# Behind the attention: outputs' turns moved to the odd steps between the input products, and the passage to those steps reordered

## The chip, the cores and the metric

The kernel runs on all 8 cores of one Trainium2 chip. Each core computes one image of the batch with the same program, and no core waits for another. The time is the device time in microseconds (us) of the slowest core.

## The reference

One image is 64 x 64 tokens of 256 channels. A layer norm, an attention over all 4,096 tokens (queries, keys, values of 32 channels) and an output projection are added to the tokens; then the tokens go, normed again, through a gated recurrence over the whole sequence, whose state is handed from token to token.

```python
q, k, v = (relu(ln(x) @ W + b) for W, b in ((Wq, bq), (Wk, bk), (Wv, bv)))
x = x + relu(softmax(q @ k.T) @ v @ Wo + bo)          # 4096 tokens, 256 channels
t = ln(x)
for n in range(4096):                                 # h, c: 256 channels
    i, o = sigmoid(t[n] @ U_i + b_i + h @ V_i), sigmoid(t[n] @ U_o + b_o + h @ V_o)
    g = tanh(t[n] @ U_c + b_c + h @ V_c)
    c = h * c + i * g
    h = o * tanh(c)
    out[n] = x[n] + h
```

## The kernel before

The sequence is cut into 64 segments of 64 tokens that advance side by side, each after 48 steps of warm-up, so there are 112 steps of 64 columns. A tile of the attention is 128 tokens, which is two steps of all segments; there are 32 tiles. Tile a is attended in slots (a, 0) to (a, 7), one for each 512 keys. Each engine has its list of work by slot, written by hand, and semaphores alone order the engines. The recurrence runs three tiles behind the attention; steps 0 to 57 (`KEPT` is 58) lie in the slots, and steps 58 to 111 come after them, in the part that the change touches.

A step on TensorE (PE) is the state products, the high parts of h and then the low ones, for gates i and g (24 matmuls of 64 columns), and `output_products` for gate o (12 matmuls). Their results are added in PSUM to input products that PE put there ahead of time: for each pair of steps 24 matmuls of 128 columns for i and g (`inputs_ig`) and 12 for o (`inputs_o`). ScalarE (ACT) takes the tanh of i and g (L988, in halves L1001), of o (`output_gate`, L1011) and of the cell (L1015, in halves L1006). VectorE (DVE) forms the cell and h. With h the next step can begin. `inputs_o` writes the one bank that `output_gate` reads, and waits for it (`o_act`) in the odd step.

From step `FREE` on the two halves of the 256 channels are handled one after the other (`halved_products`, `halved_step`), so that the first is ready earlier; before it whole steps are run (`state_products`, `first_hidden`). FREE is 62. At the step FREE - 1 DVE also waits for its last result and raises three semaphores of the second half.

From step `FIRST_OUT` (60) on, `outputs_after(n)` says which tile of outputs is due behind step n: one at each step from 60 to 70, and then one at each even step from 72 on. PE turns the hidden state with two transposes (`turn_hidden`, L1352), DVE adds x (`output`, L767), and SyncE (SP) stores the tile in two DMAs. Output 31 comes behind the last step, and after it DVE compares two states (L823 on) and makes a flag that every engine reads.

The input products of the next pair of steps stand at the end of PE's list of a step, behind the turn:

```python
                for o in outputs_after(n):
                    turn_hidden(o, o)
                ...
                elif n % PER == 0 and more:
                    inputs_ig(t + 1, range(0, EARLY))       # even step, EARLY is 17
                elif more:
                    inputs_ig(t + 1, range(EARLY, IG))      # odd step, the other 7
                    inputs_o(t + 1)
```

The passage: the last attention tile (31) is mixed (L1179, L1187, the latter after GpSimd's, that is POOL's, `probs_lo`, L420), copied, turned (`turn_mix`), projected (`project_out`, L1202) and added to x. Tiles 30 and 31 are normed (L976, behind three small instructions of POOL), turned (`turn_tokens`, L1208) and split into `l_hi` (`token_high`, ACT) and `l_lo` (`token_low`, DVE), and only then can their input products begin. All of these share the bank `misc`.

Of the kernel before, what the change touches and what calls it, by code (L numbers as in the profile page):

```python
# [7 lines left out]
def metaformer_layer(nc, x, Wq, bq, Wk, bk, Wv, bv, Wo, bo,  # L8
# [39 lines left out]
    EPS_C, EPS_T = 1e-6, 1e-5  # L48
    LAG = 3
    KEPT = PER * (TILES - LAG)  # L50
    FREE = KEPT + 4
    FIRST_OUT = KEPT + 2


    HIGH_LAG, MIX_LAG = 2, 2
# [17 lines left out]
    with ctx:  # L73
# [181 lines left out]
        def outputs_after(n):  # L255

            newest = (n - WARM - 2) // PER
            if n < FIRST_OUT:
                return ()
            return (n - FIRST_OUT,) if n - FIRST_OUT <= newest else (newest,) * (n % PER == 0)  # L260

        def kept_step(n):
            return n < KEPT
# [1 line left out]
        def z_part(n, g):  # L265
            return z_step[n % 2][:, g * S:(g + 1) * S]
# [7 lines left out]

        def z_hidden(n):
            return z_part(n, 1).rearrange("p (k b) -> p k b", b=SEGS)

        def output_tile(o):
            return (WARM // PER + o) % TILES
# [161 lines left out]
        def _(dve):  # L441
# [195 lines left out]

            def row_sums(a):
                dve.wait_ge(projected, a + 1)
                V.reciprocal(rsum[:, :], misc[:, 0:1]).then_inc(rsum_ready, 1)  # L640

            def attended_added(a):
                dve.wait_ge(attended, a + 1)
# [8 lines left out]

            def token_low(a):
                dve.wait_ge(l_hi_done, a + 1)
                V.scalar_tensor_tensor(l_lo[:, :, a * P:(a + 1) * P], misc[:, 0:C].rearrange("p (k n) -> p k n", k=KC), token_shift[:, :],
                                       l_hi[:, :, a * P:(a + 1) * P], ALU.add, ALU.subtract).then_inc(l_lo_done, 1)


# [14 lines left out]
            def cell_state(sig, n, kept=False):  # L673
                input_gate(sig, n, kept)
                cell_sum(sig, n, kept)
# [77 lines left out]
            def first_hidden(n):  # L753

                two_h = h_all[:, :, n % L, :]
                dve.wait_ge(first.c_act, n + 1)
                V.scalar_tensor_tensor(two_h, t_o[:, :, :], 1.0, t_c[:, :, :], ALU.add, ALU.mult).then_inc(first.h_hi_ready, 1)
                dve.wait_ge(first.h_hi_ready, n + 2)
                V.tensor_tensor(h_lo[:, :, :], two_h, state_top(n), ALU.subtract).then_inc(first.h_lo_ready, 1)
                V.scalar_tensor_tensor(hc[:, :, :], two_h, 0.5, two_c[:, :, :], ALU.mult, ALU.mult).then_inc(first.hc_ready, 1)  # L760
# [34 lines left out]
                    recurrence_setup(u, c)  # L795
            kept_hidden(KEPT - 1)
            kept_low(KEPT - 1)
            token_low(TILES - 2)
            for n in range(KEPT, STEPS):
                if n >= FREE:  # L800
                    halved_step(n)
                else:
                    cell_state(first, n)
                    first_hidden(n)
                if n == FREE - 1:
                    dve.wait_ge(first.hc_ready, FREE + 1)
                    for state_ready in (second.hc_ready, second.h_lo_ready, second.h_hi_ready):
                        dve.sem_inc(state_ready, 1)
                if n == KEPT:
                    row_sums(TILES - 1)  # L810
                    attended_added(TILES - 1)
                    token_stats(TILES - 1)
                for o in outputs_after(n):
                    output(o, o)
                if n == KEPT + 2:
                    token_low(TILES - 1)
# [56 lines left out]
        def _(act):  # L873
# [89 lines left out]

            def copy_turned(a):
                act.wait_ge(mix_turned, a + 1)
                A.activation(mix_t[:, :], misc[0:2 * VW, 0:P], ACT.Copy).then_inc(mix_ready, 1)

            def attended_scaled(a):
                act.wait_ge(rsum_ready, a + 1)
                wait(act, t_ready, a)  # L970
                A.activation(attn[:, :], misc[:, 1:C + 1], ACT.Relu, scale=rsum[:, :]).then_inc(attended, 1)

            def token_norm(a):
                act.wait_ge(l_rstd_ready, 3 * (a + 1))
# [2 lines left out]

            def token_high(a):
                act.wait_ge(l_turned, a + 1)
                A.activation(l_hi[:, :, a * P:(a + 1) * P], misc[:, 0:C].rearrange("p (k n) -> p k n", k=KC),  # L980
                             ACT.Identity, bias=token_shift[:, :]).then_inc(l_hi_done, 1)


# [60 lines left out]
            for u in range(TILES):  # L1044
                for c in range(CHUNKS):
                    slot(u, c)
            cell_tanh(first, KEPT - 1, True)
            token_norm(TILES - 2)
            token_high(TILES - 2)
            copy_mix(TILES - 1)  # L1050
            for n in range(KEPT, STEPS):
                pair = ((0, first, n + 1), (1, second, n - FREE + 1)) if n >= FREE else ()
                if n < FREE:
                    gates(first, n, n // PER % 2)
                for k, sig, count in pair:
                    gates_half(k, sig, n, count)
                if n == KEPT:
                    copy_turned(TILES - 1)
                output_gate(first, n)
                for k, sig, count in pair:  # L1060
                    tanh_half(k, sig, count)
                if n < FREE:
                    cell_tanh(first, n)
                if n == KEPT:
                    attended_scaled(TILES - 1)
                if n == KEPT + 1:
                    token_norm(TILES - 1)
                if n == KEPT + 2:
                    token_high(TILES - 1)
# [20 lines left out]
        def _(pe):  # L1090
# [99 lines left out]

            def turn_mix(a):
                pe.wait_ge(mix_copied, a + 1)
                misc_free(mix_ready, a + 1)
                E.transpose(misc[0:2 * VW, 0:P], mix_q[:, :], ident[:, :]).then_inc(mix_turned, 1)

            def project_out(a):
                pe.wait_ge(mix_ready, a + 1)
                misc_free(attended, a + 1)
                if a == 0:
                    pe.wait_ge(wo_loaded, 3 * 16)  # L1200
                    pe.wait_ge(wo_ready, 2)
                E.matmul(misc[:, 0:C + 1], mix_t[:, :], Wo_x[:, :], start=True, stop=True).then_inc(projected, 1)  # L1202

            def turn_tokens(a):
                pe.wait_ge(l_normed, a + 1)
                misc_free(l_lo_done, a + 1)
                for c in range(KC):
                    last = E.transpose(misc[:, c * P:(c + 1) * P], l_n[:, c * P:(c + 1) * P], ident[:, :])  # L1208
                last.then_inc(l_turned, 1)


# [135 lines left out]
            def turn_hidden(n, o):  # L1347

                a = output_tile(o)
                wait(pe, y_ready, n - 1)  # L1350
                for c in range(KC):
                    last = E.transpose(score_ps[n % 2][:, c * P:(c + 1) * P],  # L1352
                                       h_all[:, c, PER * a:PER * (a + 1), :].rearrange("p t b -> p (t b)"), ident[:, :])
                last.then_inc(h_turned, 1)

            def slot(u, c):
# [23 lines left out]
                    mix_high(*divmod(CHUNKS * u + c - HIGH_LAG, CHUNKS))  # L1380
                if CHUNKS * u + c >= MIX_LAG:
                    mix_low(*divmod(CHUNKS * u + c - MIX_LAG, CHUNKS))
                if (u, c) == (TILES - 1, CHUNKS - 1):
                    inputs_ig(KEPT // PER)
                if (u, c) == (0, 2):
                    turn_tops(misc, l_peaks, 2)
                if (u, c) == (0, 3):
# [51 lines left out]
            for u in range(TILES):  # L1439
                for c in range(CHUNKS):  # L1440
                    slot(u, c)
            EARLY = 3 * PRODUCTS - 1
            turn_tokens(TILES - 2)
            for c in range(CHUNKS - HIGH_LAG, CHUNKS):
                mix_high(TILES - 1, c)
            for c in range(CHUNKS - MIX_LAG, CHUNKS):
                mix_low(TILES - 1, c)
            inputs_o(KEPT // PER)
            for n in range(KEPT, STEPS):
                t = n // PER  # L1450
                more = t + 1 < STEPS // PER
                if n >= FREE:
                    halved_products(n, t % 2)
                else:
                    state_products(first, n, t % 2, state_top(n - 1))
                if n == KEPT:
                    turn_mix(TILES - 1)
                if n == FREE:
                    inputs_o(t)
                output_products(first, n, t % 2, state_top(n - 1))  # L1460
                if n == KEPT:
                    project_out(TILES - 1)
                for o in outputs_after(n):
                    turn_hidden(o, o)
                if n == FREE - 2:
                    turn_tokens(TILES - 1)
                elif n == FREE - 1:
                    inputs_ig(t + 1)
                elif n % PER == 0 and more:
                    inputs_ig(t + 1, range(0, EARLY))  # L1470
                elif more:
                    inputs_ig(t + 1, range(EARLY, IG))
                    inputs_o(t + 1)
            pe.wait_ge(first.h_hi_ready, STEPS + 1)
            pe.wait_ge(second.h_hi_ready, STEPS - FREE + 1)
# [56 lines left out]
```

## Time and profile before

| | us |
|---|---|
| median of 3 runs | 543.69 (543.64 to 544.54) |
| the profiled execution | 543.94 |
| its span, first to last instruction, slowest core | 542.1 |
| spans of the 8 cores | 539.9 to 542.1 |
| PE busy in the span | 495.7 (91%) |
| DVE busy | 445.9 (82%) |
| ACT busy | 361.0 (67%) |
| POOL busy | 339.8 (63%) |

The span is 1.84 us short of the profiled execution's own time. All rows are of core 0, one of three cores with a span of 542.1 us. A row of the timeline gives the start, the duration, the engine, the line and the operation. Matmuls are pipelined: 0.19 or 0.22 us is the duration of one, while the distance of two starts is much shorter.

### The profile page before, as it was taken

How to read it: one execution, taken by the hardware profiler on the slowest of the kernel's cores; microseconds unless marked ns; L12 is line 12 of the kernel's file. 1: busy time of each engine (PE TensorE's matmuls, PEld its weight loads, DVE VectorE, ACT ScalarE, POOL GpSimd, SP SyncE). 2: the span in 40 equal slices, each digit the busy share in tenths (PEclk: the TensorE clock that was granted, in tenths of full speed). 3: DMA queues.
4: the chain of work that ended last, by engine and by line, in shares of the span. 5: the costliest groups of instructions: out<-in, count | busy, mean ns of one | idle time of the engine just before them, and what ended most of it. 6: DMA issues, size and time to landing. Idle time of an engine off the chain costs nothing.

```text
span 542.1 us, 26675 instructions; the slowest of 8 cores (539.9 to 542.1 us)
## 1 busy us (share of the span) xinstructions
PE 495.7 (91%) x11046; PEld 436.6 (81%) x11046; DVE 445.9 (82%) x1676; ACT 361.0 (67%) x974; POOL 339.8 (63%) x409
## 2 busy tenths in 40 slices
PE   0598967899999999999999999999988999999993
PEld 0365545788988988898898898889987999999992
DVE  2896488799899989989989998999956887777775
ACT  0799648777777777777777777777774555555552
POOL 4365679989988988998998898899881000000000
PEclk9999979999999999999999999999999999999997
DMA  5930000000000000000000000000000221111111
GB/s 118 220 103 2 1 1 2 2 4 4 3 4 4 3 4 4 3 4 3 4 4 4 2 5 3 4 5 2 4 4 12 55 50 33 33 32 33 33 33 32
DMA packets 11919, 11.89 MB, mean 22 GB/s; under 512 B 2000, under 2 KB 11796, under 8 KB 11796
## 3 DMA queue, kind: packets, MB, share of 16 engines
q1 hardware_dynamic: 11358, 10.07, 7.9%
q8 instruction: 89, 1.46, 1.1%
q14 instruction: 34, 0.28, 0.2%
q10 hardware_dynamic: 438, 0.08, 0.1%
HBM read 5.95 MB, written 4.19 MB: 19 GB/s over the span
## 4 chain that ended last, share of the span: by engine, by line
PE 77%; POOL 6%; DVE 5%; ACT 5%; issue 4%; DMA 1%; SPq 0%; DVEq 0%; POOLq 0%; ACTq 0%
PE bank L1255 11%; PE bank L1240 10%; PE bank L1233 10%; PE bank L1168 9%; PE bank L1155 9%; PE bank L1309 6%; PE bank L1179 5%; PE bank L1187 4%; POOL probs_lo L420 3%; PE bank L1337 3%; PE bank L1202 2%; PE bank L1096 2%; DMA bias_rows<-in_L_conv_bq_dram 1%; PE bank L1208 1%; ACT g_n L929 1%
## 5 line engine op out<-in xcount | busy, mean ns | idle before, releaser
L420 POOL TENSOR_TENSOR probs_lo<-probs 128x512 f16<-128x512 f32 x256 | 262.7, 1052 | 27.6 <-ACT probs L958 15.9
L558 DVE TENSOR_REDUCE chunk_max<-bank 128x1 f32<-128x512 f32 x256 | 173.6, 680 | 8.6 <-PE bank L1155 7.6
L958 ACT ACTIVATE probs<-bank 128x512 f32<-128x512 f32 x256 | 151.5, 594 | 7.6 <-PE bank L1168 6.1
L1168 PE MATMUL bank<-queries,keys 128*128 128x128 f16 x1024 | 99.5, 220 | 1.1 <-ACT queries L952 0.8
L1155 PE MATMUL bank<-keys,queries 128*128 128x512 f16 x256 | 98.4, 385 | 2.0 <-DVE chunk_max L558 2.0
L1255 PE MATMUL bank<-l_hi,U_hi 128*128 128x64 f16 x696 | 79.2, 193 | 0.0
L1255 PE MATMUL bank<-l_lo,U_hi 128*128 128x64 f16 x696 | 79.2, 193 | 0.0
L1255 PE MATMUL bank<-l_hi,U_lo 128*128 128x64 f16 x696 | 79.2, 193 | 0.0
L1255 PEld LDWEIGHTS bank<-l_lo,U_hi 128*128 128x128 f16 x696 | 62.6, 98 | 19.8
L1179 PE MATMUL bank<-vals,probs 128*128 128x66 f16 x1024 | 74.7, 195 | 1.8 <-ACT mix_q L962 1.8
L1255 PEld LDWEIGHTS bank<-l_hi,U_hi 128*128 128x128 f16 x696 | 64.5, 98 | 0.8
L1187 PE MATMUL bank<-vals,probs_lo 128*128 128x33 f16 x1024 | 64.9, 178 | 0.2 <-POOL probs_lo L420 0.2
L1255 PEld LDWEIGHTS bank<-l_hi,U_lo 128*128 128x128 f16 x696 | 62.6, 98 | 0.0
L1168 PEld LDWEIGHTS bank<-queries,keys 128*128 128x128 f16 x1024 | 60.4, 97 | 2.7 <-ACT queries L952 1.6
L1233 PE MATMUL bank<-l_hi,U_hi 128*128 128x128 f16 x324 | 58.3, 220 | 0.0
L1233 PE MATMUL bank<-l_lo,U_hi 128*128 128x128 f16 x324 | 58.1, 219 | 0.0
L1233 PE MATMUL bank<-l_hi,U_lo 128*128 128x128 f16 x324 | 58.1, 219 | 0.0
L1001 ACT ACTIVATE t_all<-bank 128x128 f32<-128x128 f32 x100 | 25.6, 277 | 47.8 <-PE bank L1309 47.8
L1179 PEld LDWEIGHTS bank<-vals,probs 128*128 128x128 bf16 x1024 | 52.8, 99 | 5.1 <-ACT mix_q L962 2.4
L1240 PE MATMUL bank<-h_hi,V_hi 128*128 128x64 f16 x696 | 48.4, 193 | 0.0
L1240 PE MATMUL bank<-h_hi,V_lo 128*128 128x64 f16 x696 | 48.4, 193 | 0.0
L1240 PEld LDWEIGHTS bank<-h_hi,V_lo 128*128 128x128 f16 x696 | 44.8, 98 | 3.2
(219 smaller groups left out, 1433.3 us busy)
## 6 DMA issues: line engine op xcount, KB each, us to landing
x_all<-in_x_dram SPq DMA_DIRECT2D x16, 256.0 KB, 7.4
out_dram<-y_out SPq DMA_DIRECT2D x64, 64.0 KB, 2.1
V_raw<-in_L_ffn_V_i_dram SPq DMA_DIRECT2D x1, 256.0 KB
U_raw<-in_L_ffn_U_i_dram SPq DMA_DIRECT2D x1, 256.0 KB
V_raw<-in_L_ffn_V_c_dram SPq DMA_DIRECT2D x1, 256.0 KB
U_raw<-in_L_ffn_U_c_dram SPq DMA_DIRECT2D x1, 256.0 KB
V_raw<-in_L_ffn_V_o_dram SPq DMA_DIRECT2D x1, 256.0 KB
U_raw<-in_L_ffn_U_o_dram SPq DMA_DIRECT2D x1, 256.0 KB
```

What stands on the lines that cost most here:

```text
L420: pool.tensor_tensor(probs_lo[:, k % PARTS, :], probs[:, k % FULL, :], probs_top[:, k % FULL, :], ALU.subtract).then_inc(low_done, 1)
L558: V.tensor_reduce(chunk_max[:, c:c + 1], peak_bank(u, c)[:, :], AX.X, ALU.max).then_inc(peak_read, 1)
L958: A.activation(probs[:, k % FULL, :], score_ps[k % 2][:, :], ACT.Exp, bias=LN_SHIFT, scale=score_scale).then_inc(exp_done, 1)
L1001: A.activation(t_ig[:, :].rearrange("p (g k b) -> p g k b", g=2, k=KC)[:, :, k, :], z.rearrange("p (g b) -> p g b", g=2), ACT.Tanh, scale= ...
L1155: E.matmul(peak_bank(u, c)[:, :], queries[:, u * P:(u + 1) * P], keys[:, c * CH:(c + 1) * CH], start=True, stop=True).then_inc(peak_scored, 1)
L1168: last = E.matmul(score_ps[c % 2][:, j * P:(j + 1) * P], keys[:, c * CH + j * P:c * CH + (j + 1) * P], queries[:, u * P:(u + 1) * P], star ...
L1179: E.matmul(mix_ps[:, 0:2 * VW], probs_top[:, k % FULL, part], vals[:, t, :], start=t == 0, stop=False, skip_group_check=True)
L1187: last = E.matmul(mix_ps[:, 0:VW], probs_lo[:, k % PARTS, part], vals[:, t, 0:VW], start=False, stop=t == TILES - 1, skip_group_check=True)
L1233: E.matmul(area, a, b, start=k in (0, IG) or halved and k == PRODUCTS, stop=False, skip_group_check=True)
L1240: return E.matmul(z_step[n % 2][:, j * SEGS:(j + 1) * SEGS], w[:, c, j * P:(j + 1) * P], h[:, c, :], start=False, stop=False, skip_group_c ...
L1255: E.matmul(z_step[n % 2][:, j * SEGS:(j + 1) * SEGS], a, b, start=k == 0, stop=False, skip_group_check=True)
L1309: return E.matmul(half_area(m, j)[:, n % PER, :], w[:, c, j * P:(j + 1) * P], h[:, c, :], start=False, stop=False, skip_group_check=True)
```

## The change

In the steady part the outputs from the fourteenth on are turned in the odd steps, between the input products of i and g and those of o; the split of the 24 products goes from 17 in the even and 7 in the odd step to 21 and 3. Outputs begin at step 62, not 60. Halved steps begin at 60, not 62.

In the passage the input products of tile 29 leave slot (31, 7) and stand between and behind the last mixing products; `turn_mix` moves ahead of step 58 and `project_out` ahead of its output products; `turn_tokens(30)` goes behind step 58 and no longer ahead of the last mixing products. Tile 31 gets a bank of its own, `score_ps[1]`, for its turns. ACT's and DVE's lists follow.

```diff
-    FREE = KEPT + 4
-    FIRST_OUT = KEPT + 2
+    FREE = KEPT + 2
+    FIRST_OUT = KEPT + 4
@@ outputs_after
-            return (n - FIRST_OUT,) if n - FIRST_OUT <= newest else (newest,) * (n % PER == 0)
+            return (n - FIRST_OUT,) if n - FIRST_OUT <= newest else (newest,) * (n % PER == 1 and n - FIRST_OUT > newest + 1)
+        def token_bank(a):
+            return score_ps[1] if a == TILES - 1 else misc
@@ DVE
-            token_low(TILES - 2)
             for n in range(KEPT, STEPS):
...
                     cell_state(first, n)
+                    if n == KEPT:
+                        row_sums(TILES - 1)
                     first_hidden(n)
...
                 if n == KEPT:
-                    row_sums(TILES - 1)
                     attended_added(TILES - 1)
+                    token_low(TILES - 2)
                     token_stats(TILES - 1)
@@ ACT
             cell_tanh(first, KEPT - 1, True)
+            copy_mix(TILES - 1)
+            copy_turned(TILES - 1)
             token_norm(TILES - 2)
-            token_high(TILES - 2)
-            copy_mix(TILES - 1)
...
-                if n == KEPT:
-                    copy_turned(TILES - 1)
                 output_gate(first, n)
...
                 if n == KEPT:
                     attended_scaled(TILES - 1)
+                    token_high(TILES - 2)
@@ PE, turn_hidden
+                if n == 1:
+                    pe.wait_ge(l_lo_done, TILES)
@@ PE, slot
-                if (u, c) == (TILES - 1, CHUNKS - 1):
-                    inputs_ig(KEPT // PER)
@@ PE, behind the slots
-            EARLY = 3 * PRODUCTS - 1
-            turn_tokens(TILES - 2)
-            for c in range(CHUNKS - HIGH_LAG, CHUNKS):
-                mix_high(TILES - 1, c)
-            for c in range(CHUNKS - MIX_LAG, CHUNKS):
-                mix_low(TILES - 1, c)
-            inputs_o(KEPT // PER)
+            EARLY = 3 * PRODUCTS + 3
+            mix_high(TILES - 1, CHUNKS - 2)
+            mix_low(TILES - 1, CHUNKS - 2)
+            mix_high(TILES - 1, CHUNKS - 1)
+            inputs_ig(KEPT // PER, range(0, 10))
+            mix_low(TILES - 1, CHUNKS - 1)
+            inputs_ig(KEPT // PER, range(10, IG))
+            turn_mix(TILES - 1)
             for n in range(KEPT, STEPS):
...
                 if n == KEPT:
-                    turn_mix(TILES - 1)
-                if n == FREE:
+                    project_out(TILES - 1)
+                if n in (KEPT, FREE):
                     inputs_o(t)
                 output_products(first, n, t % 2, state_top(n - 1))
                 if n == KEPT:
-                    project_out(TILES - 1)
+                    turn_tokens(TILES - 2)
+                rest = n % PER == 1 and more and n > FREE + 1
+                if rest:
+                    inputs_ig(t + 1, range(EARLY, IG))
                 for o in outputs_after(n):
                     turn_hidden(o, o)
-                if n == FREE - 2:
+                if n == FREE:
                     turn_tokens(TILES - 1)
                 elif n == FREE - 1:
                     inputs_ig(t + 1)
+                elif n == FREE + 1:
+                    inputs_ig(t + 1)
+                    inputs_o(t + 1)
+                elif n == KEPT:
+                    pass
                 elif n % PER == 0 and more:
                     inputs_ig(t + 1, range(0, EARLY))
-                elif more:
-                    inputs_ig(t + 1, range(EARLY, IG))
+                elif rest:
                     inputs_o(t + 1)
```

## Rows read from the trace of the kernel before

**Rows 1.** The page's head and its chain that ended last, by engine.

```profile
span 542.1 us, 26675 instructions; the slowest of 8 cores (539.9 to 542.1 us)
...
PE 77%; POOL 6%; DVE 5%; ACT 5%; issue 4%; DMA 1%; ACTq 0%; DVEq 0%; POOLq 0%
```

**Rows 2.** Windows: stretch, its length, busy us (instructions) by engine, granted clock, DMA.

```profile
402.45:406.98 4.53, 2.90 (x61) 2.72 (x58) 2.19 (x8) 1.91 (x6) 2.25 (x5) 1.00 0.03 5
406.98:422.07 15.09, 12.74 (x283) 11.79 (x281) 9.01 (x37) 6.19 (x21) 1.46 (x3) 1.00 0.08 19
422.07:529.55 107.48, 107.43 (x2596) 103.96 (x2594) 86.00 (x498) 56.00 (x235) 0.00 (x0) 1.00 0.15 37
529.55:542.10 12.55, 3.51 (x80) 2.65 (x77) 5.99 (x33) 2.38 (x10) 0.00 (x0) 0.75 0.12 31
```

**Rows 3.** Timeline of PE, one pair of steps, 470.4 to 475.1.

```profile
470.45 0.19 PE L1309 MATMUL bank<-h_all,V_lo 128*128 128x64 bf16 x1
...
471.51 0.41 PE L1352 MATMUL bank<-ident,h_all 128*128 128x128 f32 x2
...
471.76 0.22 PE L1233 MATMUL bank<-l_hi,U_hi 128*128 128x128 f16 x1
...
472.71 0.19 PE L1309 MATMUL bank<-h_all,V_lo 128*128 128x64 bf16 x1
...
473.78 0.22 PE L1233 MATMUL bank<-l_hi,U_lo 128*128 128x128 f16 x1
...
474.12 0.22 PE L1233 MATMUL bank<-l_hi,U_lo 128*128 128x128 f16 x1
474.31 0.23 PE L1233 MATMUL bank<-l_hi,U_hi 128*128 128x128 f16 x1
...
474.99 0.19 PE L1309 MATMUL bank<-h_all,V_lo 128*128 128x64 bf16 x1
```

**Rows 4.** Timeline of ACT in the odd step of rows 3.

```profile
473.98 0.28 ACT L1011 ACTIVATE t_all<-bank 128x128 f32<-128x128 f32 x1
474.33 0.40 ACT L1006 ACTIVATE t_c<-two_c 128x64 f32<-128x64 f32 x2
```

**Rows 5.** Timeline of PE, starts of steps 63 and 64.

```profile
422.07 0.19 PE L1309 MATMUL bank<-h_all,V_lo 128*128 128x64 bf16 x1
...
424.45 0.19 PE L1309 MATMUL bank<-h_all,V_lo 128*128 128x64 bf16 x1
```

**Rows 6.** Timeline of PE (starts of steps 110, 111) and DVE at the end.

```profile
529.55 0.19 PE L1309 MATMUL bank<-h_all,V_lo 128*128 128x64 bf16 x1
...
531.74 0.20 PE L1309 MATMUL bank<-h_all,V_lo 128*128 128x64 bf16 x1 [0.70 <-DVE h_all L704]
...
534.57 0.42 DVE L767 SCALAR_TENSOR_TENSOR y_out<-bank,x_all 128x256 f32<-128x256 f32 x1
534.91 0.28 DVE L823 TENSOR_TENSOR gaps<-h_all,warm_h 128x126 f32<-128x126 f32 x1
```

**Rows 7.** Timelines of POOL, DVE, PE and ACT in the passage.

```profile
401.53 2.03 POOL L420 TENSOR_TENSOR probs_lo<-probs 128x512 f16<-128x512 f32 x2
...
403.81 0.29 DVE L738 SCALAR_TENSOR_TENSOR h_hi<-t_all,bank 128x128 f16<-128x128 f32 x1 [0.35 <-ACT bank L1015]
...
408.56 0.46 PE L1202 MATMUL bank<-Wo_x,mix_t 66*128 66x257 f32 x1 [0.26 <-ACT mix_t L966]
...
410.02 0.19 PE L1292 MATMUL bank<-h_all,V_lo 128*128 128x64 bf16 x1
...
412.42 0.31 ACT L1015 ACTIVATE t_c<-two_c 128x128 f32<-128x128 f32 x1 [0.85 <-DVE two_c L670]
...
413.11 0.20 PE L1292 MATMUL bank<-h_all,V_lo 128*128 128x64 bf16 x1 [0.64 <-DVE h_all L757]
...
418.60 0.20 PE L1309 MATMUL bank<-h_all,V_lo 128*128 128x64 bf16 x1
...
419.38 0.20 PE L1309 MATMUL bank<-h_all,V_lo 128*128 128x64 bf16 x1 [0.36 <-DVEq L808]
```

More of the change, by code:

```diff
@@ L639, in row_sums @@
                 dve.wait_ge(projected, a + 1)
-                V.reciprocal(rsum[:, :], misc[:, 0:1]).then_inc(rsum_ready, 1)
+                V.reciprocal(rsum[:, :], token_bank(a)[:, 0:1]).then_inc(rsum_ready, 1)
             def attended_added(a):
@@ L654, in token_low @@
                 dve.wait_ge(l_hi_done, a + 1)
-                V.scalar_tensor_tensor(l_lo[:, :, a * P:(a + 1) * P], misc[:, 0:C].rearrange("p (k n) -> p k n", k=KC), token_shift[:, :],
+                V.scalar_tensor_tensor(l_lo[:, :, a * P:(a + 1) * P], token_bank(a)[:, 0:C].rearrange("p (k n) -> p k n", k=KC), token_shift[:, :],
                                        l_hi[:, :, a * P:(a + 1) * P], ALU.add, ALU.subtract).then_inc(l_lo_done, 1)
@@ L965, in copy_turned @@
                 act.wait_ge(mix_turned, a + 1)
-                A.activation(mix_t[:, :], misc[0:2 * VW, 0:P], ACT.Copy).then_inc(mix_ready, 1)
+                A.activation(mix_t[:, :], token_bank(a)[0:2 * VW, 0:P], ACT.Copy).then_inc(mix_ready, 1)
             def attended_scaled(a):
@@ L970, in attended_scaled @@
                 wait(act, t_ready, a)
-                A.activation(attn[:, :], misc[:, 1:C + 1], ACT.Relu, scale=rsum[:, :]).then_inc(attended, 1)
+                A.activation(attn[:, :], token_bank(a)[:, 1:C + 1], ACT.Relu, scale=rsum[:, :]).then_inc(attended, 1)
             def token_norm(a):
@@ L979, in token_high @@
                 act.wait_ge(l_turned, a + 1)
-                A.activation(l_hi[:, :, a * P:(a + 1) * P], misc[:, 0:C].rearrange("p (k n) -> p k n", k=KC),
+                A.activation(l_hi[:, :, a * P:(a + 1) * P], token_bank(a)[:, 0:C].rearrange("p (k n) -> p k n", k=KC),
                              ACT.Identity, bias=token_shift[:, :]).then_inc(l_hi_done, 1)
@@ L1192, in turn_mix @@
                 pe.wait_ge(mix_copied, a + 1)
-                misc_free(mix_ready, a + 1)
-                E.transpose(misc[0:2 * VW, 0:P], mix_q[:, :], ident[:, :]).then_inc(mix_turned, 1)
+                if a == TILES - 1:
+                    pe.wait_ge(exp_done, CHUNKS * TILES)
+                else:
+                    misc_free(mix_ready, a + 1)
+                E.transpose(token_bank(a)[0:2 * VW, 0:P], mix_q[:, :], ident[:, :]).then_inc(mix_turned, 1)
             def project_out(a):
                 pe.wait_ge(mix_ready, a + 1)
-                misc_free(attended, a + 1)
+                if a < TILES - 1:
+                    misc_free(attended, a + 1)
                 if a == 0:
@@ L1201, in project_out @@
                     pe.wait_ge(wo_ready, 2)
-                E.matmul(misc[:, 0:C + 1], mix_t[:, :], Wo_x[:, :], start=True, stop=True).then_inc(projected, 1)
+                E.matmul(token_bank(a)[:, 0:C + 1], mix_t[:, :], Wo_x[:, :], start=True, stop=True).then_inc(projected, 1)
             def turn_tokens(a):
                 pe.wait_ge(l_normed, a + 1)
-                misc_free(l_lo_done, a + 1)
+                if a == TILES - 1:
+                    pe.wait_ge(attended, a + 1)
+                else:
+                    misc_free(l_lo_done, a + 1)
                 for c in range(KC):
-                    last = E.transpose(misc[:, c * P:(c + 1) * P], l_n[:, c * P:(c + 1) * P], ident[:, :])
+                    last = E.transpose(token_bank(a)[:, c * P:(c + 1) * P], l_n[:, c * P:(c + 1) * P], ident[:, :])
                 last.then_inc(l_turned, 1)
```

## The prediction

> **What bounds the kernel now.** I read the page first, then the windows behind the attention, then the timeline of PE step by step, and ACT's and DVE's beside it where PE stood still. The page says that PE has 77% of the chain that ended last [rows 1]. The windows cut the part that the change touches in four [rows 2]. From step 63 to step 110, 107.48 us, PE is busy for 107.43: it never runs dry. From step 58 to 63 it is busy for 12.74 of 15.09 us, and ahead of step 58 for 2.90 of 4.53. So the steady part is bound by PE's list, and the passage by waits. The granted clock is 1.00 in all three.
>
> "Busy" hides one thing, which only the starts show. In an odd step PE's matmuls start at 474.12 and 474.31, where input products otherwise start 0.056 apart (17 take 471.76 to 472.71, 0.95 us) [rows 3]. That is a stall of 0.13: `inputs_o` waits for the tanh of gate o, which starts at 473.98 and lasts 0.28 [rows 4]. The o products are thus free at 1.60 us after the step's start at 472.71, whatever PE did before. In step 63, which has a turn as well, PE arrives later than that and doesn't stall: 2.38 us [rows 5] against 2.28, so a turn that costs 0.25 (471.51 to 471.76) added only 0.10.
>
> The other floor is the recurrence itself. Step 110 has no input products behind it, PE stands 0.70 before step 111, and the step takes 2.19 us [rows 6]. Even steps take 2.265 and odd ones 2.28 [rows 3], so it lies just under PE's list.
>
> **Steady part, steps 63 to 109.** All counts of instructions stay; only their places change.
> - An even step without a turn: 2.265 - 0.25 + 4 x 0.056 = 2.24. It stays over the floor of 2.19.
> - An even step with a turn (64 to 74): 2.265 + 4 x 0.056 = 2.49.
> - An odd step: 1.07 of step products (472.71 to 473.78), 3 products 0.17, a turn 0.25, which makes 1.49; then PE waits to 1.60, and 12 products take 0.68 (474.31 to 474.99): 2.28, as now [rows 3]. Step 75 has no turn and only a longer stall: 2.28 too.
>
> 24 odd steps x 2.28 + 6 x 2.49 + 17 x 2.24 = 107.74, against 107.48 now [rows 2]: **+0.26**. The new order fills the stall (0.42 of cover instead of 0.39) hardly better than the old; what the 17 lighter even steps win (0.43), the turns in the even steps up to 74 lose, as the odd steps with a turn no longer get the stall as a discount.
>
> One term hangs on what a moved product costs. The row says 0.056. The Trainium skill, page "TensorE: Matmul & The Clock Gate", section "Back-to-back issue gap", gives about 81 ns for each matmul of 128 columns in a stream of weight loads and matmuls; by that an even step would gain 0.10 more than I count, 2.3 us over 23 steps. The trace disagrees with it here (0.056), and the sum goes by the trace.
>
> **The end.** Output 30 now comes behind step 111, so on DVE it stands ahead of output 31 and the comparison of states. One output takes DVE 0.34 until the next instruction starts (534.57 to 534.91) [rows 6]: **+0.34**. The store of 31 moves along with it.
>
> **The passage.** h of step 57 is there at 403.81 + 0.29 = 404.10, yet step 58 begins at 406.98, because PE stands in `turn_tokens(30)`, which is fed by POOL's norm, which queues behind POOL's last `probs_lo` (to 403.56) [rows 2, 7]. Afterwards PE has from 402.45: three groups of four mixing products (0.12 each, an estimate from the 36 step products that take 1.07, 0.03 each [rows 3]), 10 input products to 403.37, the wait for POOL to 403.6, one more group, 14 products, 0.78, and `turn_mix`, 0.11. Step 58 starts at about 404.62: **2.36 earlier**.
> - Step 58: state products 0.71, `project_out` 0.51 (0.46 is one of its two matmuls with its drain) [rows 7], `inputs_o` 0.67, output products 0.35, so the o products end at 406.86, later than the cell's values. That is the new wait: in ACT's list `cell_tanh` stands behind `output_gate`, which starts 0.20 after PE's last one (473.98 against 473.78) [rows 3, 4]; the tanh of the cell follows 0.18 later (my estimate: two operations of ACT of 0.28 overlap by a third), and from its start to the next step it is 0.69 (412.42 to 413.11) [rows 7]. Step 59 starts at 407.93: 3.31 against 3.04 now (406.98 to 410.02).
> - Step 59: DVE has tile 31's addition and statistics and now also `token_low(30)` ahead of the gates, but the row sum is done earlier. By my count DVE's addition, `token_low` and statistics then end 1.8 after the step's start, where they end now too (without `token_low`, but held until the row sum and the scaling behind h). So I take the same 3.1 as now (410.02 to 413.11) [rows 7]. PE waits with `inputs_ig(30)` for `token_low(30)` until about 409.3, needs 24 x 0.056 = 1.34, and is through by 410.6. Step 60 at 411.03.
> - Step 60 is now the first halved one. It inherits step 62's stall, 0.78 from the start to the second half (418.60 to 419.38) [rows 7], then 0.47 of products, 0.67 of `inputs_o`, 0.35, and 0.20 + 0.18 + 0.57 as before (474.33 is 1.62 after its step's start, the floor is 2.19): 3.22. Step 61 at 414.25.
> - Step 61: 1.07 + 36 x 0.056 = 3.09; `l_lo` of tile 31 comes at about 415.25 (behind the last of DVE's halved step 60, which ends 0.6 after step 61's start, and some 0.4 long), just before PE asks for it at 415.32. Step 62: 2.49. Step 63 at 419.83.
>
> Now it is 15.09 from step 58 to 63 [rows 2], then 15.21. So the 2.36 are kept but for 0.12: **-2.24**. What hides the parts costed at nothing: the transposes of tiles 30 and 31 lie in PE's waits of steps 58 and 60; if `l_lo` of tile 31 were 0.3 late, PE would lose 0.3.
>
> **Sum.** -2.24 + 0.26 + 0.34 = -1.64. The profiled execution would go from 543.94 to 542.30, and the median, which is 0.25 under it, from 543.69 to 542.05. I take 542.0. Unknown are step 58's and 59's lengths (each 0.3 either way: 2.8 and 3.6 bound step 58, by whether the tanh of the cell waits for gate o at all) and the odd step's stall, between none (the floor, 2.19) and the whole turn uncovered (2.53).
>
> **Rivals.**
> - *The passage gives little.* Several lists meet in steps 58 to 61; one that is late by 0.5 to 1.2 us, above all the chain addition, statistics, norm, turn, `l_lo` of tile 31, which now has one whole step less before its products are wanted, stops PE at `inputs_ig(31)`. For it: the margin there is 0.07. Against it: the chain as a whole starts 2.4 earlier. 542.6 to 543.4, within 0.2% for most of it. Chance 0.18.
> - *The turns cost odd steps more (slower than before).* If PE, coming out of two fp32 transposes, is not ready at 1.60, or the tanh of gate o comes later, every one of 24 odd steps grows. Loss and gain are even at 0.07 a step, and at 0.11 it is slower by 0.2%. With the whole turn uncovered, 0.25 a step: 548. For it: nothing in the trace has a turn directly ahead of `inputs_o`. Against it: a product starts 0.25 after a turn in both kinds of step. Chance 0.08.
> - *The stall goes altogether*, as gate o's tanh comes 0.1 earlier: odd steps fall to the floor of 2.19, 24 x 0.09 = 2.2, 539.9. Against it: nothing on ACT's list in a halved step changes. Chance 0.04.
> - *A moved product costs more than 0.056*, because its weight load isn't hidden in a longer run; 23 even steps with four more at 0.1 instead of 0.056 would take 4.0 more: 546. Against it: 17 in a row show no such thing. That is the case towards which the skill's 81 ns points. Chance 0.02.
> - The forecast itself, 541.3 to 542.6: chance 0.68.
>
> **The numbers.** A measurement of this kernel can tell about 0.2%, 1.09 us. Faster than 542.6: the forecast and the third rival, 0.72. Within: the first, 0.18. Slower: 0.10. The range for 8 in 10 reaches from 541.2 to 543.3, which takes in the forecast and the most of the first rival.
>
> **What would show it.** In the profile after, step 58 starts near 404.6, step 63 near 419.8, step 110 near 527.6, and two L767 stand in a row at the end of DVE. An odd step is 2.28 long with PE starts 0.1 or more apart ahead of the o products, an even one 2.24. Wrong is the prediction if step 58 is held by anything but PE's own list, if PE has an idle row ahead of `inputs_ig(30)` or `(31)` that lasts beyond the next h, or if an odd step isn't 2.28.

## The result and the profile after

The changed kernel takes 542.62 us (median of 15 runs, 541.77 to 544.25) against 543.86 us for the kernel before beside it. Now and then an execution falls into a slower state of the chip (here one of 15 of the kernel before, 595.98 us), and all medians and ratios of this document leave such executions out. The ratio is 0.998, with a 95% interval from 0.9972 to 0.9988: 1.1 us less, between 0.65 and 1.5 (the medians are 1.24 apart). The forecast was 542.0 and 1.64 less. So the direction held and the range held, but the gain is smaller than forecast. It lies on the 0.2% that I had called the limit of what can be told from no change, and the median lies 0.02 above the band that I had given to the forecast itself (541.3 to 542.6).

Lines of code have moved: of the rows below, L1303 and L1320 are the state products of a whole and of a halved step (L1292 and L1309 before), L1244 the input products (L1233), L1365 the turns (L1352), L1016 the tanh of gate o (L1011), L1020 and L1011 that of the cell (L1015, in halves L1006), L771 the outputs (L767) and L828 the comparison (L823).

The page's head and the chain that ended last of the profiled execution (541.77 us, the shortest of the 15) answer to [rows 1]; PE's share of the chain has grown from 77 to 81%, POOL's has fallen from 6 to 4.

```profile
span 540.0 us, 26691 instructions; the slowest of 8 cores (538.4 to 540.0 us)
...
PE 81%; DVE 5%; ACT 5%; POOL 4%; issue 3%; DMA 1%; ACTq 0%; DVEq 0%; POOLq 0%
```

The two slowest cores are not the same one, and cores differ by some 2 us in when they reach step 57 (399.1 to 401.5 before, 399.0 to 400.8 after), and from run to run. So the spans are no measure of the change. Lengths from step 57 to 110 are: in these two kernels they agree between cores within 0.2 us. The windows of core 3 after, from step 57's products to step 58's, to step 63's, to step 110's and to the end (columns as in [rows 2]):

```profile
400.87:404.56 3.69, 3.65 (x97) 3.46 (x95) 2.29 (x11) 1.66 (x5) 3.51 (x5) 1.00 0.01 2
404.56:419.70 15.14, 13.33 (x296) 12.30 (x293) 9.35 (x49) 7.66 (x27) 1.72 (x4) 1.00 0.01 3
419.70:527.82 108.12, 107.87 (x2596) 102.51 (x2594) 86.53 (x499) 56.16 (x235) 0.00 (x0) 1.00 0.16 39
527.82:540.00 12.18, 3.40 (x80) 2.64 (x77) 6.24 (x34) 2.38 (x10) 0.00 (x0) 0.81 0.14 36
```

Before, the first stretch was this, on core 0; the other three are in [rows 2]:

```profile
400.94:406.98 6.04, 4.41 (x110) 4.23 (x108) 3.09 (x13) 2.70 (x7) 3.76 (x6) 1.00 0.02 4
```

PE was busy for 4.41 of 6.04 us and now for 3.65 of 3.69: its wait ahead of step 58 is gone. From step 58 to 63 it takes 15.14 us against 15.09, and from 63 to 110 108.12 against 107.48.

PE's timeline of one odd and one even step after, and ACT's gate o in the odd one, answer to [rows 3, 4]:

```profile
471.08 0.19 PE L1320 MATMUL bank<-h_all,V_lo 128*128 128x64 bf16 x1
...
472.15 0.22 PE L1244 MATMUL bank<-l_hi,U_hi 128*128 128x128 f16 x1
...
472.32 0.39 PE L1365 MATMUL bank<-ident,h_all 128*128 128x128 f32 x2
...
472.69 0.23 PE L1244 MATMUL bank<-l_hi,U_hi 128*128 128x128 f16 x1
...
473.37 0.19 PE L1320 MATMUL bank<-h_all,V_lo 128*128 128x64 bf16 x1
...
474.43 0.22 PE L1244 MATMUL bank<-l_hi,U_hi 128*128 128x128 f16 x1
...
475.61 0.19 PE L1320 MATMUL bank<-h_all,V_lo 128*128 128x64 bf16 x1
```

```profile
472.35 0.28 ACT L1016 ACTIVATE t_all<-bank 128x128 f32<-128x128 f32 x1
```

The odd step (from 471.08) is 2.29 us long. Its turn starts at 472.32 and the products of o at 472.69, 0.37 later, where a turn that is followed by ready work takes 0.25: the remaining 0.12 is the old stall, at 1.61 after the step's start (1.60 before). The even step is 2.24 long. Both are as forecast.

The starts of steps 58 to 63 on PE (the brackets name PE's idle time and its releaser), and the two tanh of step 58 on ACT, answer to [rows 7]:

```profile
404.56 0.19 PE L1303 MATMUL bank<-h_hi,V_lo 128*128 128x64 f16 x1
...
407.85 0.20 PE L1303 MATMUL bank<-h_all,V_lo 128*128 128x64 bf16 x1 [0.64 <-DVE h_all L761]
...
410.89 0.20 PE L1320 MATMUL bank<-h_all,V_lo 128*128 128x64 bf16 x1 [0.27 <-DVE h_all L761]
...
414.11 0.20 PE L1320 MATMUL bank<-h_all,V_lo 128*128 128x64 bf16 x1 [0.52 <-DVE h_all L708]
...
417.21 0.19 PE L1320 MATMUL bank<-h_all,V_lo 128*128 128x64 bf16 x1
...
419.70 0.19 PE L1320 MATMUL bank<-h_all,V_lo 128*128 128x64 bf16 x1
```

```profile
407.00 0.28 ACT L1016 ACTIVATE t_all<-bank 128x128 f32<-128x128 f32 x1 [1.16 <-PE bank L1348]
407.17 0.30 ACT L1020 ACTIVATE t_c<-two_c 128x128 f32<-128x128 f32 x1
```

Step lengths are 3.29, 3.04, 3.22, 3.10 and 2.49 (forecast 3.31, 3.10, 3.22, 3.09, 2.49). In step 58, ACT stands 1.16 us for gate o, and the tanh of the cell goes right behind it.

The end on DVE, which answers to the last two of [rows 6], and the start of step 111 on PE ahead of it: two outputs, and the comparison 0.66 behind the first.

```profile
530.01 0.20 PE L1320 MATMUL bank<-h_all,V_lo 128*128 128x64 bf16 x1 [0.96 <-DVE h_all L708]
...
532.75 0.75 DVE L771 SCALAR_TENSOR_TENSOR y_out<-bank,x_all 128x256 f32<-128x256 f32 x2
533.41 0.28 DVE L828 TENSOR_TENSOR gaps<-h_all,warm_h 128x126 f32<-128x126 f32 x1
```

### The profile page after: what moved, and what is told of

Its sections match the earlier page's. It is cut to its first block, busy times and chain, and to the rows that moved or that the text cites. A ratio compares the mean times of both kernels' runs of the same rounds, so it can differ in the third digit from the quotient of the medians.

```text
span 540.0 us, 26691 instructions; the slowest of 8 cores (538.4 to 540.0 us)
## 1 busy us (share of the span) xinstructions
PE 496.3 (92%) x11046; PEld 435.1 (81%) x11046; DVE 446.3 (83%) x1686; ACT 361.8 (67%) x978; POOL 340.1 (63%) x409
## 4 chain that ended last, share of the span: by engine, by line
PE 81%; DVE 5%; ACT 5%; POOL 4%; issue 3%; DMA 1%; ACTq 0%; DVEq 0%; POOLq 0%
PE bank L1266 11%; PE bank L1251 11%; PE bank L1244 10%; PE bank L1172 10%; PE bank L1159 9%; PE bank L1320 7%; PE bank L1183 6%; PE bank L1191 4%; PE bank L1348 3%; PE bank L1210 3%; PE bank L1100 2%; POOL probs_lo L424 2%; PE bank L1365 1%; ACT g_n L934 1%; PE bank L1219 1%
## 5 line engine op out<-in xcount | busy, mean ns | idle before, releaser
L1006 ACT ACTIVATE t_all<-bank 128x128 f32<-128x128 f32 x104 | 26.7, 278 | 48.8 <-PE bank L1320 48.8
L1244 PE MATMUL bank<-l_hi,U_hi 128*128 128x128 f16 x324 | 58.5, 220 | 0.2 <-ACT t_all L1016 0.2
L1244 PE MATMUL bank<-l_hi,U_lo 128*128 128x128 f16 x324 | 58.3, 219 | 0.0
L1244 PE MATMUL bank<-l_lo,U_hi 128*128 128x128 f16 x324 | 58.2, 219 | 0.0
```

The source lines that it names most:

```text
L1006: A.activation(t_ig[:, :].rearrange("p (g k b) -> p g k b", g=2, k=KC)[:, :, k, :], z.rearrange("p (g b) -> p g b", g=2), ACT.Tanh, scale= ...
L1244: E.matmul(area, a, b, start=k in (0, IG) or halved and k == PRODUCTS, stop=False, skip_group_check=True)
```

## The experiments

For each run I took, on all 8 cores, the starts of the weight loads that open steps 57 and 110; the table has the mean length between them and from step 110 to the end of the span. The ratios are to runs of the kernel before beside them. Within one kernel the lengths to step 110 agree between cores within 0.2 us (but for e10), while the tails behind it scatter between cores by 0.4 to 0.7 us.

| kernel | 57 to 110, us | 110 to end, us | time, us | ratio (95%) |
|---|---|---|---|---|
| before | 128.61 | 12.27 | 543.86 | |
| changed | 126.90 | 12.44 | 542.62 | 0.998 (0.9972 to 0.9988) |
| e1 passage only | 126.26 | 12.13 | 541.35 | 0.9948 (0.9934 to 0.9961) |
| e2 steady part only | 128.84 | 12.51 | 544.27 | 1.0016 (1.0003 to 1.0029) |
| e3 changed, again | 126.94 | 12.52 | 542.55 | 0.9978 (0.9969 to 0.9988) |
| e4 split 19 and 5 | 125.43 | 12.46 | 540.77 | 0.9946 (0.9933 to 0.996) |
| e5 split 17 and 7 | 126.11 | 12.48 | 541.09, one run | |
| e6 split 24 and 0 | 130.98 | 12.53 | 546.95, one run | |
| e7 projection behind | 126.45 | 12.62 | 541.79 | 0.9969 (0.9956 to 0.9981) |
| e8 output 30 at 110 | 126.91 | 12.18 | 542.66 | 0.9974 (0.9964 to 0.9985) |
| e9 e4, e7 and e8 | 124.98 | 12.21 | 540.16 | 0.9929 (0.9915 to 0.9943) |
| e10 tokens first | 129.94 | 12.44 | 545.86 | 1.0033 (1.0021 to 1.0045) |

**e1: the passage alone.** The changed kernel with the steady part of before.

```diff
-            EARLY = 3 * PRODUCTS + 3
+            EARLY = 3 * PRODUCTS - 1
-            ... else (newest,) * (n % PER == 1 and n - FIRST_OUT > newest + 1)
+            ... else (newest,) * (n % PER == 0)
+                for o in outputs_after(n):
+                    turn_hidden(o, o)
                 if rest:
                     inputs_ig(t + 1, range(EARLY, IG))
-                for o in outputs_after(n):
-                    turn_hidden(o, o)
```

> The reordered passage alone (halved steps from 60, outputs from 62); the steady part as before: turns in even steps ahead of all input products, split 17 and 7. If the predicted terms are right, the passage gives about 2.3 us up to step 63, step 111 has no second output, and the steps with turns in both of a pair keep 4.65 us: step 110 begins 2.5 us earlier in relation to step 57 than before, and the time is about 2.5 us under before, more than the whole change gave. If the rival is right that the passage gives little, it is within 1 us of before.

It is 2.35 us shorter up to step 110 (2.5 expected), and the median is 2.3 under the runs of before beside it. The passage gives more than the whole change.

**e2: the steady part alone.** The kernel before with the other split, and the turns of outputs in odd steps.

```diff
-            ... else (newest,) * (n % PER == 0)
+            ... else (newest,) * (n % PER == 1 and n - FIRST_OUT > newest + 1)
-            EARLY = 3 * PRODUCTS - 1
+            EARLY = 3 * PRODUCTS + 3
+                rest = n % PER == 1 and more and n >= FREE
+                if rest:
+                    inputs_ig(t + 1, range(EARLY, IG))
                 for o in outputs_after(n):
                     turn_hidden(o, o)
...
                 elif more:
-                    inputs_ig(t + 1, range(EARLY, IG))
+                    if not rest:
+                        inputs_ig(t + 1, range(EARLY, IG))
                     inputs_o(t + 1)
```

> The kernel before with only the steady part changed: split 21 and 3, turns in the odd steps between the products once one is due each pair. By the predicted terms: 19 lighter even steps 0.025 each less, 5 even steps with a turn 0.22 more each, 4 odd ones 0.10 less, step 58 0.2 more, the second output at the end 0.34 more: in all 0.6 to 0.9 us slower than before. If the stall was filled as the order seems to aim at, it would be 19 x 0.1 = 2 us faster.

It is 0.23 longer to step 110 and 0.23 behind it, and the median is 0.6 over before: slower, and the interval excludes 1. The "filled stall" of 2 us is refuted. From step 63 to 110 this kernel takes 107.48, the same as before: the lighter even steps win back what the turns there cost, and the 0.23 lies between steps 58 and 63.

**e3: the changed kernel again,** beside the others of that chip.

> The changed kernel once more, beside the others on one chip: 1.6 us under before by the sum of the terms, 1.1 by the runs so far.

The traces give 1.67 less to step 110 and 0.25 more behind it, 1.4 in all; the times give 1.2, with an interval (0.65 to 1.7) that holds both numbers that I had offered.

**e4: split 19 and 5.**

```diff
-            EARLY = 3 * PRODUCTS + 3
+            EARLY = 3 * PRODUCTS + 1
```

> The changed kernel with the split 19 and 5. Theory: the products of o are free 1.60 us after the odd step's start whatever PE did before, and a step is never shorter than 2.19. Then 5 products and the turn (0.53) fill the stall, an odd step is 2.27 to 2.28, an even one without a turn falls to 2.19 (from 2.24), a pair with two turns from 4.77 to 4.65: 1.7 us less than the changed kernel, 3.3 less than before. Rival (a moved product always costs its 0.056, no floor in either step): no difference to the changed kernel.

1.5 us less than the changed kernel (1.7 expected). PE's starts of an odd, an even and the next odd step:

```profile
469.81 0.20 PE L1320 MATMUL bank<-h_all,V_lo 128*128 128x64 bf16 x1
...
472.11 0.19 PE L1320 MATMUL bank<-h_all,V_lo 128*128 128x64 bf16 x1
...
474.30 0.20 PE L1320 MATMUL bank<-h_all,V_lo 128*128 128x64 bf16 x1
```

The odd step is 2.30 long (2.27 to 2.28 expected), and the even one 2.19, the length of the step that had no input products at all [rows 6]: the recurrence's floor. The rival, in which a product costs the same wherever it stands, falls.

**e5 and e6: the split the other ways,** 17 and 7, and 24 and 0, in the same line of the code (`EARLY = 3 * PRODUCTS - 1` and `4 * PRODUCTS`).

> The changed kernel with the split 17 and 7 and the turns left in the odd steps. Theory with a floor of 2.19 us a step: an even step without a turn, whose PE list is 2.015 long, takes 2.19; the odd one, whose list has no room for a stall, 2.39; a pair 4.58 against 4.52. The pairs with two turns gain 0.12. From step 58 to 110 about 123.4 us, as the changed kernel (123.3). Without the floor 120.5.

> The changed kernel with all 24 products in the even step. Theory: the odd step stays 2.28, as the o products are free only 1.60 after its start (the turn of 0.25 is all its cover), and every one of 23 even steps grows by 0.17: 3.9 us more from step 58 to 110, 127.2. Rival (PE's list alone counts, work moved is neither lost nor won): 123.3, as the changed kernel.

With 17 and 7 (e5) an even, then an odd step:

```profile
481.47 0.19 PE L1320 MATMUL bank<-h_all,V_lo 128*128 128x64 bf16 x1
...
483.65 0.20 PE L1320 MATMUL bank<-h_all,V_lo 128*128 128x64 bf16 x1
...
486.01 0.19 PE L1320 MATMUL bank<-h_all,V_lo 128*128 128x64 bf16 x1
```

The even step is at the floor, 2.18, though PE's list is only 2.015 long. The odd one is 2.36 and not 2.39. The expectation missed by 0.9 over the stretch (122.5 from step 58 to 110, 123.4 expected): some 0.03 of it lies in each of 17 odd steps, as a turn between products costs PE 0.22 here and not 0.25, some 0.2 in the pairs with two turns (4.62, not 4.65), and most of the rest in two single long steps (the next section tells of them), which cost 0.15 less here than in the changed kernel.

With 24 and 0 (e6) an odd step with its turn and its o products, and the even one behind it:

```profile
464.63 0.19 PE L1320 MATMUL bank<-h_all,V_lo 128*128 128x64 bf16 x1
...
465.70 0.41 PE L1365 MATMUL bank<-ident,h_all 128*128 128x128 f32 x2
...
466.23 0.23 PE L1244 MATMUL bank<-l_hi,U_hi 128*128 128x128 f16 x1
...
466.91 0.19 PE L1320 MATMUL bank<-h_all,V_lo 128*128 128x64 bf16 x1
...
469.32 0.19 PE L1320 MATMUL bank<-h_all,V_lo 128*128 128x64 bf16 x1
```

The o products start 1.60 after the step's start again (466.23 against 464.63), 0.53 behind the turn, and the odd step is 2.28 long, with three products less. The even step grows to 2.41, and the stretch by 4.1 us (3.9 expected). With 7, 5, 3 and 0 products ahead of it, the odd step takes 2.36, 2.30, 2.29 and 2.28 in the rows: a floor of its own, set by gate o's tanh.

**e7: the projection behind the output products of step 58.**

```diff
-                if n == KEPT:
-                    project_out(TILES - 1)
                 if n in (KEPT, FREE):
                     inputs_o(t)
                 output_products(first, n, t % 2, state_top(n - 1))
                 if n == KEPT:
+                    project_out(TILES - 1)
                     turn_tokens(TILES - 2)
```

> The changed kernel with the projection of tile 31 behind step 58's output products, not ahead of its input products. Theory: step 58 (3.29 us) is long because the cell's tanh stands behind gate o's on ScalarE's list, which waits for PE's projection, input and output products. Half a microsecond less ahead of them makes the step 0.5 shorter; from step 58 to 110 it is 122.8, if the addition and statistics of tile 31, which start later, don't hold step 59 or the input products of tile 31. If step 58 is held by something else, nothing changes.

PE's starts of steps 58 and 59, and ACT's two tanh between them:

```profile
404.76 0.19 PE L1303 MATMUL bank<-h_hi,V_lo 128*128 128x64 f16 x1
...
407.62 0.20 PE L1303 MATMUL bank<-h_all,V_lo 128*128 128x64 bf16 x1 [0.23 <-DVE h_all L761]
```

```profile
406.69 0.28 ACT L1016 ACTIVATE t_all<-bank 128x128 f32<-128x128 f32 x1 [0.64 <-PE bank L1348]
406.86 0.30 ACT L1020 ACTIVATE t_c<-two_c 128x128 f32<-128x128 f32 x1
```

Step 58 is 2.86 long instead of 3.29, and nothing behind it takes this back (0.45 less to step 110). Gate o is what held the step, as the prediction said.

**e8: output 30 at step 110.**

```diff
-            ... (n % PER == 1 and n - FIRST_OUT > newest + 1)
+            ... ((n % PER == 1 and n - FIRST_OUT > newest + 1 and n < STEPS - 1) or n == STEPS - 2)
```

> The changed kernel with output 30 turned at step 110, as before the change, and not at 111. Theory: the second output ahead of the last one costs 0.2 to 0.34 us on VectorE and SyncE behind step 111: the tail from step 111's start gets that much shorter, all else is the same.

The tail is 0.26 shorter, and the stretch ahead of it unchanged. In the time, its 0.9974 and the changed kernel's 0.998 can't be told apart.

**e9: e4, e7 and e8 together.**

> The changed kernel with the split 19 and 5, the projection behind the output products of step 58, and output 30 at step 110. If the three effects seen one by one add up: step 58 to 110 in 121.35 us (123.3 less 1.5 and 0.45), a tail 0.3 shorter, 2.2 us under the changed kernel and 3.6 us under before: about 540.2.

They add up: 121.34 us from step 58 to 110, 1.93 less to step 110 than the changed kernel, 0.23 less behind it, and 540.16 us, 3.9 us under the runs of before beside it. It beats both kernels.

**e10: the turn of tile 30's tokens ahead of the last mixing products.**

```diff
 ACT        cell_tanh(first, KEPT - 1, True)
+            token_norm(TILES - 2)
             copy_mix(TILES - 1)
             copy_turned(TILES - 1)
-            token_norm(TILES - 2)
 PE         inputs_ig(KEPT // PER, range(0, 10))
+            turn_tokens(TILES - 2)
             mix_low(TILES - 1, CHUNKS - 1)
...
-                if n == KEPT:
-                    turn_tokens(TILES - 2)
```

> The changed kernel with the turn of tile 30's tokens ahead of the last group of mixing products again (its norm on ScalarE ahead of the copies of tile 31); all other moves stay. Theory: this one place held step 58 in the kernel before; from step 57's start to step 58's it takes 5.9 to 6.0 us again (3.63 in the changed kernel, 6.04 before), and all that the passage gave is gone: 1 to 1.3 us slower than before. Rival (the gain came from taking the 24 input products out of the slot and out of the list ahead of step 58): it stays near 3.7.

```profile
406.45 0.33 PE L1219 MATMUL bank<-ident,l_n 128*128 128x128 f32 x1 [1.99 <-ACT l_n L981]
```

PE waits 1.99 us there, and on cores 2, 4, 5 and 6 it is 5.85 from step 57 to 58. So this one place in PE's list makes 2.2 of the 2.4 us that step 58 comes earlier; the other moves, that of the 24 input products among them, give 0.19 (6.04 to 5.85). The kernel is slower than expected, 1.8 us over before (1.1 to 2.4 by the interval) and not 1.0 to 1.3; the last section shows what came on top.

## Why the prediction came out as it did

The forecast was 1.64 us less. The traces of the changed kernel have 1.71 less to step 110 and 0.17 more behind it (means of 8 cores), 1.5 less in all, and the times 1.1 (0.65 to 1.5), which is as near as the cores' spread ahead of step 57 lets the slowest of eight be read. Term by term, from the starts on PE:

- **Step 58 earlier, 2.36.** Measured 2.35 (6.04 to 3.69; by the starts of the weight loads, which e10's expectation uses, 2.41: 6.04 to 3.63). e10 shows that the wait in `turn_tokens(30)` is the cause of 2.2 of it.
- **Steps 58 to 63, 0.12 longer.** Measured 0.05 longer (15.14 against 15.09). The new wait in step 58 was named and is shown by e7. `l_lo` of tile 31 was in time, but only just: PE's 24 step products of step 61 end at about 415.18 (414.11 and 1.07), and DVE is done at 415.13. PE's 36 input products then run without a gap (step 61 is 3.10 long), so the rival that the passage gives little fell. With a margin of 0.05 there was some luck in it.

```profile
414.65 0.48 DVE L659 SCALAR_TENSOR_TENSOR l_lo<-bank,token_shift,l_hi 128x256 f16<-128x256 f32 x1
```

- **Steps 63 to 110, 0.26 longer: this is the term that was mis-sized.** Measured 0.64. The steps themselves are as forecast (2.49, 2.24, 2.28; the ordinary ones sum to 107.74, the forecast). The error is in what I subtracted. The rates of the kernel before (2.265, 2.28, and 2.38 for the four odd steps with a turn) sum to 107.2, not to the 107.48 measured, which holds one single long step (78, 2.48). So the new order costs about 0.5 in ordinary steps. The changed kernel has two single long steps, 78 (2.42, 0.18 too long) and 87 (2.49, 0.20 too long), for which I had no term. By the last sign of being wrong in the prediction, an odd step that isn't 2.28, step 87 counts against it.

PE only shows the end of such a stall. It begins on DVE, which stands still for 0.2 us ahead of forming the cell (`two_c`) and waits for nothing that the profile shows ("issue"); ACT's tanh, h and PE's next step follow late. Step 87 after:

```profile
477.26 0.36 DVE L704 TENSOR_TENSOR two_c<-i_g,hc 128x64 f32<-128x64 f32 x2 [0.21 <-issue]
...
477.52 0.40 ACT L1011 ACTIVATE t_c<-two_c 128x64 f32<-128x64 f32 x2 [0.37 <-DVE two_c L704]
...
477.81 0.37 DVE L708 SCALAR_TENSOR_TENSOR h_all<-t_all,t_c 128x64 f32<-128x64 f32 x2 [0.19 <-ACT t_c L1011]
477.83 0.22 PE L1244 MATMUL bank<-l_hi,U_lo 128*128 128x128 f16 x1
478.09 0.20 PE L1320 MATMUL bank<-h_all,V_lo 128*128 128x64 bf16 x1
```

The one in step 77 after, whose late second half lengthens step 78, and the one in step 78 before:

```profile
454.58 0.23 DVE L704 TENSOR_TENSOR two_c<-i_g,hc 128x64 f32<-128x64 f32 x1 [0.18 <-issue]
```

```profile
458.23 0.36 DVE L700 TENSOR_TENSOR two_c<-i_g,hc 128x64 f32<-128x64 f32 x2 [0.21 <-issue]
```

- **The end, 0.34 longer.** Measured 0.17 in the means of the tail (12.27 to 12.44) and 0.26 by e8; these scatter with the cores. On DVE the comparison starts 3.40 behind step 111's start (533.41 against 530.01), where it was 3.17 (534.91 against 531.74): 0.23, and this distance is the firmer measure. So the term was 0.1 too large: a second output doesn't cost a whole 0.34, as the last output used to start 2.83 behind step 111's start (534.57) and the first of the two now starts 2.74 behind it (532.75). That the old one waited for its own turn on PE fits, but was not tried.
- **The stall ahead of the o products.** That moving the turn would hardly fill it was right, and so the steady part brings no gain to set against what it costs: e2 loses 0.6, and e1 without it is 1.2 us under the changed kernel. What I didn't ask in the prediction is which split would fill it. The same rows had the answer: 0.53 of cover is 5 products and a turn.
- **What a moved product costs.** In e6 24 in a row take 467.98 to 469.32, 0.056 each, and the rival in which a moved product costs more is out. The Trainium skill, "TensorE: Matmul & The Clock Gate", section "Back-to-back issue gap", gives about 81 ns for a matmul of 128 columns in a stream of weight loads and matmuls. That doesn't hold in this trace, where it is 56 ns.

Why DVE stands still there stays open. It does so on all 8 cores alike and at fixed places: once in steps 63 to 109 of before, e1 and e2 (step 78, 77 and 78), twice in the changed kernel and in e3 to e10 (77 and 87). About 0.7 us behind each of the three above, one of the core's transfers of instructions starts (458.91, 455.24 and 477.92). That DVE waits for its own instructions would fit, but nothing was tried on it.

## What to carry to other kernels

Where a loop is held by two engines in turn, write down for each step both floors: the recurrence's (2.19 here) and the time at which each waiting instruction of the busy engine can start (1.60 for the o products). A move of filling work pays only up to these, and the best split follows from them: fill exactly to the point of the wait (5 products and a turn, 0.53), and let the other step fall to its floor.

A wait at the head of an in-order list costs all that stands behind it: look for the instruction whose input is latest, and put behind it everything that doesn't need it. Compare a sum of ordinary steps with the same sum for the kernel before, and not with a measured stretch, which can hold single stalls. And measure a change of 0.2% by lengths inside the traces of all cores; the slowest of eight cores moved by more than the change from run to run, through what went on ahead of the part that was changed.

## What the runs showed of the hardware

The clock of PE. In e10 PE waits 1.99 or 2.00 us ahead of step 58, on each of the 8 cores. On core 2 the granted clock stays at its upper level (2.4 GHz), and on core 3 it falls to the lower one (0.50 of 2.4 GHz, that is 1.2) after the wait and is back between 410 and 412 us, in one and the same execution. Windows of core 3, then of core 2 (columns as in [rows 2]; the clock is the third value from the end):

```profile
404.30:406.40 2.10, 0.16 (x3) 0.00 (x0) 1.21 (x6) 0.88 (x2) 1.28 (x4) 1.00 0.01 4
406.40:408.00 1.60, 1.55 (x20) 1.54 (x21) 0.00 (x0) 0.23 (x1) 0.00 (x0) 0.72 0.04 10
408.00:410.00 2.00, 2.00 (x29) 1.94 (x28) 0.00 (x0) 0.47 (x2) 0.00 (x0) 0.50 0.00 0
410.00:412.00 2.00, 1.73 (x26) 1.26 (x25) 0.66 (x3) 0.42 (x3) 0.00 (x0) 0.87 0.00 0
```

```profile
404.30:406.40 2.10, 0.37 (x6) 0.36 (x7) 1.15 (x5) 0.60 (x1) 0.86 (x3) 1.00 0.01 4
406.40:408.00 1.60, 1.60 (x44) 1.59 (x43) 0.00 (x0) 0.50 (x2) 0.00 (x0) 1.00 0.04 10
408.00:410.00 2.00, 1.71 (x32) 1.44 (x28) 0.66 (x3) 0.64 (x3) 0.00 (x0) 1.00 0.00 0
```

The clock falls on four cores of the eight (0, 1, 3 and 7). They take 1.5 to 1.7 us longer than the other four from step 57 to 110 (130.6 to 130.8 against 129.1 to 129.2), and as the slowest core counts, the kernel pays for it. In the kernel before PE waited 1.63 at the same place on all 8 cores, and its clock stayed at 1.00 [rows 2]. The Trainium skill, "TensorE: Matmul & The Clock Gate", section "What's actually happening", has it that an idle PE is put back to the lower clock. On four cores this trace agrees; the other four, with the same program and a wait as long, kept the upper one.

DVE can stand still at an instruction with nothing to wait for: 0.18 to 0.21 us at `two_c`, at the same places on all 8 cores of a kernel. As DVE is in the chain from one step to the next there, every such pause comes back in the length of a step on PE (0.1 to 0.2 us).
